# Holding all four stores of the third result chunk until the last Wdu transfer has landed

## The diff under test

One constant is doubled. `GROUP` is 4 batch items, so `BATCH - HELD` goes from 8 to 0, and the extra wait stands ahead of the first store of chunk 2 instead of the third. The second block below isn't changed; it shows where the constant is used.

```diff
 PAIR = BATCH // CH_TILES
 GROUP = 2 * PAIR
-HELD = 2 * GROUP
+HELD = 4 * GROUP
```

## The computation

```python
B, L, D, BN, DELTA_SCALE = 16, 512, 512, 128, 0.1
dWd = ((h_lang @ Wdd.T + bdd) * DELTA_SCALE).reshape(B, BN, D)   # Wdd: 65536 x 128
dWu = ((h_lang @ Wdu.T + bdu) * DELTA_SCALE).reshape(B, D, BN)   # Wdu: 65536 x 128
down = relu(einsum('bld,bnd->bln', x, Wd + dWd) + bd)
up = einsum('bln,bdn->bld', down, Wu + dWu) + bu
return x + up
```

## Where the time went without the edit

| What | Value |
|---|---|
| Time, median of 3 runs | 264.25 us (263.24 to 265.18) |
| Profiled execution | span 263.4 us; no time of its own is recorded apart from the span |
| TensorE matmul busy | 206.4 us (78%) |
| VectorE busy | 129.0 us (49%) |
| ScalarE busy | 16.1 us (6%) |
| DMA over the span | 101.81 MB, mean 386 GB/s |
| Chain that ended last | DMA 48%, TensorE 47% |

### Its profile

How to read it: one execution, slowest core, us unless ns; L and a number is a source line. 1 busy time by engine, 2 the same in 40 slices (tenths; PEclk the granted TensorE clock), 3 DMA queues, 4 the chain that set the end, 5 groups by cost and what they waited for, 6 DMA issues and landing times.

```text
span 263.4 us, 2523 instructions
## 1 busy us (share of the span) xinstructions
PE 206.4 (78%) x768; PEld 58.1 (22%) x768; DVE 129.0 (49%) x194; ACT 16.1 (6%) x20; POOL 0.2 (0%) x4
## 2 busy tenths in 40 slices
PE   0575666675842879999999997999778878877993
PEld 0000000000000033343333432222222222222441
DVE  0265645454550531012120123999757777667884
ACT  0000000000000004132142221000000000000000
POOL 0000000000000000000000000000000000000000
PEclk9997775766575559999999999999999999999999
DMA  6999999999999999999999843999999999996786
GB/s 257 427 424 419 425 422 422 419 424 423 422 408 427 410 415 412 415 415 410 413 414 417 358 163 124 379 403 394 419 429 424 430 424 427 425 429 272 308 355 253
DMA packets 16757, 101.81 MB, mean 386 GB/s; under 512 B 1648, under 2 KB 1648, under 8 KB 6896
## 3 DMA queue, kind: packets, MB, share of 16 engines
q1 hardware_dynamic: 13440, 83.89, 77.8%
q10 hardware_dynamic: 3312, 17.85, 16.5%
HBM read 84.95 MB, written 16.78 MB: 386 GB/s over the span
## 4 chain that ended last, share of the span: by engine, by line
DMA 48%; PE 47%; issue 2%; DVE 1%; SPq 1%; DVEq 0%
DMA ring<-wdd 27%; PE main_ps L152 22%; DMA ring<-wdu 21%; PE gen_ps L132 14%; PE main_ps L171 11%; DVE turned L185 1%; SPq L97 0%; DVE x_sb L225 0%; DVE neck L191 0%; SPq L102 0%; SPq L121 0%; DVEq L225 0%; DVEq L191 0%
## 5 line engine op out<-in xcount | busy, mean ns | idle before, releaser
L132 PE MATMUL gen_ps<-ring,small_sb 128*32 128x512 f32 x512 | 89.5, 779 | 51.2 <-DMA ring<-wdd 35.6
L185 DVE STREAM_TRANSPOSE turned<-gen_ps 128x512 f32<-128x512 f32 x64 | 45.9, 717 | 107.0 <-PE gen_ps L132 106.1
L171 PE MATMUL main_ps<-neck,wu 128*128 128x512 f32 x128 | 61.3, 612 | 0.0
L152 PE MATMUL main_ps<-x_sb,neck 128*128 128x512 f32 x128 | 59.1, 616 | 1.6 <-DVE neck L191 1.6
L225 DVE SCALAR_TENSOR_TENSOR x_sb<-main_ps,small_sb,x_sb 128x512 f32 x64 | 45.6, 744 | 1.7
L132 PEld LDWEIGHTS gen_ps<-ring,small_sb 128*32 128x32 f32 x512 | 11.3, 120 | 123.7 <-issue 62.7
L152 PEld LDWEIGHTS main_ps<-x_sb,neck 128*128 128x128 f32 x128 | 24.4, 196 | 37.2 <-issue 33.9
L171 PEld LDWEIGHTS main_ps<-neck,wu 128*128 128x128 f32 x128 | 22.3, 189 | 39.3 <-issue 23.7
L191 DVE SCALAR_TENSOR_TENSOR wu<-turned,base 128x256 f32 x32 | 19.2, 599 | 6.4 <-DVE turned L185 6.4
L191 DVE SCALAR_TENSOR_TENSOR neck<-turned,base 128x256 f32 x32 | 19.1, 596 | 4.9 <-DVE turned L185 4.9
L238 ACT ACTIVATE neck<-main_ps,small_sb 128x512 f32 x16 | 11.0, 687 | 32.7 <-PE main_ps L152 32.6
## 6 DMA issues: line engine op xcount, KB each, us to landing
ring<-wdd SPq DMA_DIRECT2D x32, 1024.0 KB, 7.9
ring<-wdu SPq DMA_DIRECT2D x32, 1024.0 KB, 13.4
x_sb<-x SPq DMA_DIRECT2D x8, 2048.0 KB, 22.3
out<-x_sb ACTq DMA_DIRECT2D x12, 1024.0 KB, 9.0
out<-x_sb ACTq DMA_DIRECT2D x7, 512.0 KB, 2.7
wu<-bases ACTq DMA_DIRECT2D x1, 1024.0 KB, 9.8
out<-x_sb ACTq DMA_DIRECT2D x2, 256.0 KB, 2.9
small_sb<-small ACTq DMA_DIRECT2D x1, 18.5 KB, 5.0
```

The lines of the kernel that those rows point to most:

```text
L132: last = nc.tensor.matmul(gen_ps[bank][QUAD * j:QUAD * j + QUAD, :], cond_t, ring[:, slot, j * BANK:(j + 1) * BANK], start=True, stop=True)
L152: last = nc.tensor.matmul(main_ps[b % MAIN_BANKS][:, :], neck[:, b, c * NECK:(c + 1) * NECK], x_sb[:, c, b, :], start=(c == 0), stop=(c == ...
L171: nc.tensor.matmul(main_ps[u % MAIN_BANKS][:, :], wu[:, c % 2, b, :], neck[:, b, :], start=True, stop=True).then_inc(up_done, 1)
L185: nc.vector.transpose(turned[:, bank, :], gen_ps[bank][:, :]).then_inc(gen_turned, 1)
```

## Forecast, written ahead of the run

The prediction took DMA bandwidth to bound the kernel where the change acts. From 264.25 us it subtracted 3.2 us for the earlier last tile, with delayed stores costing about nothing: 261.05 us, predicted as 261.1 us, range 259.8 to 263.3 us.

## Timing with the edit

The kernel now needs 1.0% less time.

| What | Before | After |
|---|---|---|
| Time, median | 264.39 us (263.24 to 265.18, 4 runs) | 261.76 us (261.21 to 262.13, 4 runs) |
| Ratio, 95% interval | | 0.9897 (0.9859 to 0.9935) |
| Span of the profiled execution | 263.4 us | 260.3 us (time 262.13 us) |
| Last Wdu tile starts on TensorE | 242.46 us | 239.31 us |
| Last data made (end of VectorE's last addition) | 260.09 us | 256.94 us |

The kernel became faster by 1.0%. The first fence is the timeline of the kernel after, TensorE's generated tiles alone, for comparison with the earlier trace rows.

What follows compares the result with a forecast made beforehand.

Steps and rivals of the forecast that it cites:

- the rest of the kernel, of fixed length: TensorE and VectorE work behind the last Wdu tile: has fixed length, so moves by the same 3.2 us.
- Full engines until the reads end: Last Wdu reads: DMA moves some 425 GB/s; without 2.10 MB of stores reads need 4.9 us less, ending near 235.8 us.
- TensorE's pace limits the gain: Last Wdu tiles: TensorE needs 2.91 us a tile, so the last comes at 239.25 us instead of 242.46, 3.2 us earlier.
- The stores behind the reads cost nothing: Chunks 2 and 3 stored after the reads: 8.39 MB at 406 GB/s from 238 to 258.7 us, cost about nothing.
- just in time: End of kernel: the DMA queue catches up only just in time, the last data's store ending near 260 us.
- The feared case: Delayed stores below 400 GB/s or late set the end; at 360 GB/s 23.3 us, time about 262.8 us; within 1% had chance 0.41.
- the sum: Whole kernel: 264.25 us less 3.2 us for the earlier last tile, stores costing about nothing, gives 261.05 us.

## Review

### Why the prediction was right

The cause of the gain: in the kernel before, two 1 MB stores of the third chunk shared the full DMA engines with the last Wdu reads, and TensorE waited 1.59 and 1.48 us for two of the last five tiles. With the stores held back both waits are gone, the last tile starts at 239.31 us instead of 242.46, and the rest of the kernel, of fixed length, moves along. The traces show 3.15 us at that tile and 3.1 us at the end. With the two stores left out altogether instead of held, the last tile starts at 238.96 us and the kernel took 262.0 us: it is their absence from that stretch that counts.

**Full engines until the reads end.** The prediction read the stretch as bound by DMA bandwidth, at some 425 GB/s, and expected 2.10 MB less there to end the reads near 235.8 us. The bulk ended near 235.9 us; a few last packets followed until 236.7 us.

**TensorE's pace limits the gain.** It gave TensorE 2.91 us a tile and put the last tile at 239.25 us, so 3.2 of the 4.9 us that the reads save. Measured: 239.31 us. The last read was seen landed at 237.5 us and then waited 1.8 us for TensorE. With the two stores left out and the third chunk's up products at half width, the last tile came 1.35 us earlier than in the changed kernel (counted from the sixth tile from the end), and the last three tiles each waited for their reads: TensorE's pace had indeed held them back. Here 3.1 us had been expected, which took the end of the bulk of the reads for their landing; that is seen 1.6 us later.

**The stores behind the reads cost nothing.** The prediction let them start near 238 us, run at 406 GB/s to 258.7 us and catch up just in time. They ran from 238.1 to about 258.8 us, at some 405 GB/s. With 2.10 MB fewer stores the end came 21.0 us behind the last tile's start, as with all of them. One more held store, 1.05 MB, gained 1.5 us at the last tile and lost it all behind the last data, which the end followed by 5.25 us instead of 3.4 (261.98 us against 261.76). So "just in time" was literal. The feared case, stores at 360 GB/s, didn't come. Its price of 262.8 us looks low: the stores would have ended 2.6 us later (23.3 instead of 20.7 us), and with no room left that makes an estimated 263.7 us by the prediction's own sum.

**The time.** 261.05 us was forecast and 261.76 measured first, 2.6 us less than before, where the sum had 3.2 us. The interval of the first ratio is 1.7 to 3.7 us, so the two don't differ beyond it, and the traces don't show a term that was too large. More runs gave 261.60 against 264.79 us, 3.19 us less (2.6 to 4.2). What moves the traced executions most is the first group of down products, 7.1 to 10.2 us long with a mean granted clock of 1.00 to 0.71 in that stretch, far ahead of the change; that it made the first median's 0.6 us isn't shown.

**What the sum hid.** It took the two stores as one lump of bytes, and they are not equal. Counted from the fifth tile from the end, which neither store delays, the last tile starts 14.85 us later in the kernel before. With only the second store held as well it was 13.32 us, 1.5 us less; with the first left out and the second as before 11.93 us, 2.9 us less; with both held 11.64 us, 3.2 us less, in both traces of the changed kernel. The first store makes TensorE wait about 1.6 us for the third tile that starts behind it (issued at 224.1 us, the tile at 232.18 us in the kernel before), and at 2.91 us a tile TensorE cannot make that good. Without it the reads run ahead of TensorE by an estimated 0.44 us a tile (2.91 less 2.47, 1.05 MB at 425 GB/s), and the second store then costs only 0.3 us. That the lead is what absorbs it fits the waits seen (one of 0.22 us, at the last tile), but the lead itself was not varied.

### What to carry to other kernels

Where stores share full DMA engines with reads that a chain still waits for, price a deferred store by the consumer's waits that it removes, not by its bytes: here 4.9 us of transfer were 3.1 us of waits, since TensorE's own pace kept it from using the rest. The two waits were no fixed price a store either, as removing the first nearly removed the second. Before deferring more, count whether the engines behind the reads still have gaps: two stores filled them, and a third gained nothing.

### What was unexpected of the hardware

The first 16 matmul records after the Wdd stream took from 7.13 to 10.18 us in the traces of kernels that are equal up to there. In the slow case, the kernel with five stores held, the granted clock from 94 to 104 us was 0.71 on average: 0.50 in each microsecond up to 99 us and 1.00 from 100 us on. In the fast case, with three stores held, it was 1.00 throughout. In both, TensorE came from a stretch in which it waited for nearly each read; the mean granted clock from 60 to 75 and from 75 to 94 us was 0.59 and 0.61 in the slow case, 0.72 and 0.64 in the fast one. What decides between the two was not tested. The Trainium skill (TensorE: Matmul & The Clock Gate, Part 1) names two levels, 1.2 and 2.4 GHz. These rows agree: a `generate` of eight records took 1.94 us at a granted clock of 0.50 and 1.06 us at 1.00. The spread of 3 us is as large as the gain studied here.
